# The two normalisations around a layer's routed experts, by halves

## The chip, the cores and the metric

The kernel runs on one core of a Trainium2 chip. The metric is the device time of one execution in microseconds (us), shown as the median of three runs. Engines: PE (TensorE, matmuls and transposes), DVE (VectorE), ACT (ScalarE), POOL (GpSimd) and SP (SyncE, which here only issues DMAs).

## The reference, cut to what matters

Two transformer layers over 1024 tokens of width 128, attending to 6404 context rows. The first layer is attention with 16 heads, then 31 routed experts (the best three a token, gates from a softmax) and a shared one. The second layer is a similarity attention with the context, then 32 routed experts. Each part gets a normalised copy of its input. What the change touches:

```
x   = attention(x) @ Wo + bo + residual
xn  = layernorm(x)                                  # front end of the experts
aff = softmax(xn @ Wr + br); gates = top 3 of aff
res = x + xn + sum_e gates_e * (gelu(xn @ W1_e + B1_e) @ W2_e + B2_e) + shared
xn  = layernorm(res)                                # back end of the experts
Sim = (xn @ w1) + (ctx @ w2) + (xn * w3) @ ctx.T + b_sim
A   = softmax(Sim); hq_hat = A @ ctx; ...
```

`(xn * w3) @ ctx.T + ctx @ w2` is computed as one product: `(xn * w3 + w2) @ ctx.T`. The scaled and shifted rows are here called weighted rows; `xn @ w1` gives the row products.

## The kernel before, in words

Tokens lie as 8 tiles of 128 rows; `x_nat`, `res` and `xn` hold them as [128, 8, 128], `xnT` and `turned` hold them transposed as [128, 1024]. A half is four tiles, which fill one PSUM bank. The engines' programs are written out by hand, one block for each engine, and meet in semaphores; each engine runs its block in order. `link` (line 1320 on) lets DVE wait for an instruction of its own.

Front end. After the 16 heads' last pass, PE turns the attention's rows, multiplies the 8 tiles by `w_o` into banks 2 and 3 (line 819), and raises `attn_ready` once, after the eighth (L821). DVE waits for it (L1443), adds the residual to all 8 tiles in one instruction (L1445) and calls `layernorm` (from L1325): eight statistics (L1328), eight aggregates (L1331), the addition of epsilon (L1333), a wait for ACT's square root (`deviations`, L1114), a reciprocal (L1336) and eight deviations into `xn` (L1338); then `xn_ready` is raised once. Meanwhile PE runs `keep_warm_tiled` (38 products of 512 columns on parts of the array, whose results nobody reads) and four plain `keep_warm` products (L619), then waits for `xn_ready`. `turn` (L603) transposes the eight tiles, ACT copies them half by half into `xnT` (`copy_turned`, L1107), and PE makes the logits (L831) and the first hidden products (L838). DVE and ACT turn logits into gates; PE runs seven `keep_warm` products and then the experts' outputs (L866), of which it needs ACT's gelu (L1232). In the loop, an item (one expert) has two halves: hidden product, gelu, output, and DVE's four gated additions into `res` (L1485). The third output waits for the first addition (`y_read`). SP waits for `attn_ready` before it issues the loads of the first experts' weights (L430).

Back end. After the last item's additions DVE calls `layernorm` on `res` in the same way, then adds the row `bqv_row` to all of `res` (L1500), and, once both halves of `xnT` are copied, makes the weighted rows of all 1024 tokens in one instruction (L1503, into `turned`). POOL waits for those and copies the first tile's 128 columns into `ew` (`stage_ew`, L572). PE runs 27 `keep_warm` products, turns `xn`, makes the row products (L899: eight products of one column, into bank 5, that are read only at the last tile), waits for `ew_staged`, and runs the 13 chunks of the first tile's similarities (`similar`, L909; 512 context rows a chunk), in two banks by turns. ACT copies each chunk to SBUF (L1249), DVE takes its maximum (L1515) and then the row's. Then `co_tile` runs for each of the 8 tiles: PE makes a chunk of the next tile's similarities, turns a chunk of this tile's probabilities (L917) and weighs the context rows with the chunk before (L928).

Of the kernel before, what the change touches and what calls it, by code (L numbers as in the profile page):

```python
# [16 lines left out]
ALU = mybir.AluOpType  # L17
# [3 lines left out]
P = 128  # L21
BANK = 512
TOKENS = 1024
DIM = 128
TT = TOKENS // P
# [14 lines left out]
EPS = 1e-5  # L40
# [87 lines left out]
def build_program(nc, x, ctx_in, mask, wq, bq, wk, bk, wv, bv, wo, bo, ws1, bs1, ws2, bs2, we1, be1, we2, be2,  # L128
                  wr, br, w_sim, b_sim, w_qv, b_qv, gate_w, sh_gate, sh_up, sh_down, rt_gate, rt_up, rt_down, out):
    ctx = ExitStack()  # L130
    with ctx:
# [10 lines left out]
        items0 = experts0 + 1  # L142
# [30 lines left out]
        q_parts = sb("q_parts", [P, 3, TOKENS], BF16)  # L173
# [14 lines left out]
        cols = sb("cols", [P, 16])  # L188
# [12 lines left out]
        stats = sb("stats", [P, TT, 6])  # L201
# [311 lines left out]
        def _(pool):  # L513
# [56 lines left out]
            def stage_ew(q):  # L570
                pool.wait_ge(S["sim_ready"], STEPS * q + 1)
                pool.tensor_copy(ew[:, :], turned[:, bass.ds(q * P, P)]).then_inc(S["ew_staged"], 1)  # L572
            for q in range(TT):
                stage_ew(q)

# [23 lines left out]
        def turn(pe, src, banks):  # L600

            for t in range(TT):
                last = pe.transpose(ps[:, banks + t // 4, (t % 4) * P:(t % 4 + 1) * P], src[:, t, :], ident[:, :])  # L603
                if t % 4 == 3:
                    last.then_inc(S["turn_ready"], 1)

        def wait_turned(pe, n, t):

            if t % 4 == 0:
                pe.wait_ge(S["turn_copied"], 2 * n - 1 + t // 4)  # L610

        @block.tensor
        def _(pe):
# [3 lines left out]
            def keep_warm(bank, n):  # L617
                for _ in range(n):
                    pe.matmul(ps[:, bank, 0:P], ident[:, :], ident[:, :], start=True, stop=True)  # L619

            def keep_warm_tiled():
                a, b = q_parts[:, 0, :], q_parts[:, 1, :]
                for i in range(6):
                    pe.matmul(ps[:, 4 + i % 2, :], a[i % 2 * 64:i % 2 * 64 + 64, 0:P], b[i % 2 * 64:i % 2 * 64 + 64, 0:BANK], start=True, stop=True)
                for i in range(8):
                    pe.matmul(ps[:, 4 + i % 4, :], a[i % 4 * 32:i % 4 * 32 + 14, 0:P], b[i % 4 * 32:i % 4 * 32 + 14, 0:BANK], start=True, stop=True)
                for j in range(3):
                    for i in range(4):
                        pe.matmul(ps[:, 4 + i, :], a[i % 2 * 64:i % 2 * 64 + 64, 0:P], b[i % 2 * 64:i % 2 * 64 + 64, 0:BANK], start=True, stop=False)
                    for i in range(4):  # L630
                        pe.matmul(ps[:, 4 + i, :], a[i * 32:i * 32 + 14, 0:P], b[i * 32:i * 32 + 14, 0:BANK], start=False, stop=True)

            def turn_ctx(s):
                if s >= 2:
# [182 lines left out]
            for t in range(TT):  # L817
                wait_turned(pe, 2, t)
                last = pe.matmul(ps[:, 2 + t // 4, (t % 4) * P:(t % 4 + 1) * P], turned[:, t * P:(t + 1) * P], w_o[:, :],
                                 start=True, stop=True)  # L820
            last.then_inc(S["attn_ready"], 1)  # L821

            keep_warm_tiled()
            keep_warm(7, 4)
            pe.wait_ge(S["xn_ready"], 2)
            turn(pe, xn, 0)
            pe.wait_ge(S["ffn_w_loaded"], 16 * 11)
            for t in range(TT):
                wait_turned(pe, 3, t)  # L830
# [60 lines left out]

            keep_warm(4, 27)
            pe.wait_ge(S["xn_ready"], 3)
            turn(pe, xn, 6)
            for t in range(TT):
                wait_turned(pe, 4, t)
                last = pe.matmul(ps[:, 5, 2 * t:2 * t + 1], xnT[:, t * P:(t + 1) * P], cols[:, 2:3], start=True, stop=True)  # L899
            last.then_inc(S["rc_ready"], 1)  # L900

            def width(c):
                return min(BANK, KEYS - c * BANK)
# [1 line left out]
            def similar(q, c):  # L905

                pe.wait_ge(S["sim_copied"], STEPS * q + c + (2 if c == 0 else 1))
                pe.matmul(ps[:, c % 2, 0:width(c)], ew[:, :], c_T[:, c * BANK:c * BANK + width(c)], start=True, stop=True)\  # L909
                  .then_inc(S["sim_ready"], 1)  # L910
# [24 lines left out]
            pe.wait_ge(S["ew_staged"], 1)  # L935
            for c in range(STEPS):
                similar(0, c)

# [59 lines left out]
            for t in range(TT):  # L998
                if t % 4 == 0:
                    keep_warm(5, 2 + t)  # L1000
                    pe.wait_ge(S["xn_ready"], 4 + t // 4)
                last = pe.transpose(ps[:, 6 + t // 4, (t % 4) * P:(t % 4 + 1) * P], xn[:, t, :], ident[:, :])
                if t % 4 == 3:
                    last.then_inc(S["turn_ready"], 1)
# [88 lines left out]
        def _(act):  # L1093
# [119 lines left out]

            act.sem_inc(S["h_done"], 2)
            copy_turned(turned, 0)
            deviations()
            copy_turned(xnT, 0)
            act.wait_ge(S["lg_ready"], 1)
            act.activation(lg2[:, :, 0:experts0], lg[:, :, 0:experts0], ACT.Exp).then_inc(S["e_ready"], 1)
# [17 lines left out]
            for i in range(items0 // 4):  # L1237
                gelu_items(i)

            deviations()  # L1240
            copy_turned(xnT, 6)

            def width(c):
# [70 lines left out]
        def _(dve):  # L1314
            links = [0]

            def link(ins):

                links[0] += 1
                ins.then_inc(S["chain"], 1)  # L1320
                dve.wait_ge(S["chain"], links[0])
# [114 lines left out]
            for half in range(2):  # L1436
                normalise(half)

            def banks2(b):
                return ps[:, b:b + 2, :].rearrange("p b (t n) -> p (b t) n", n=DIM)  # L1440

            dve.wait_ge(S["attn_ready"], 1)  # L1443
            dve.wait_ge(S["res_ready"], 1)
            link(dve.tensor_tensor(x_nat[:, :, :], banks2(2), res[:, :, :], ALU.add))  # L1445
            dve.sem_inc(S["y_read"], 10)
            layernorm(x_nat)
            E = experts0
            for j in range(5):
                dve.memset(lg[:, :, E + j:E + j + 1], -1.0 - j)  # L1450
# [26 lines left out]
            def add_items(i):  # L1477
                for k in range(4):
                    for half in range(2):
                        n = 8 * i + 2 * k + half  # L1480
                        dve.wait_ge(S["y_ready"], n + 9)
                        dve.wait_ge(S["y_read"], n + 9)
                        for t in range(4):
                            tt = 4 * half + t
                            last = dve.scalar_tensor_tensor(out=res[:, tt, :], in0=ps[:, 2 + half, t * P:(t + 1) * P],  # L1485
                                                            scalar=gates[:, tt, 4 * i + k:4 * i + k + 1], in1=res[:, tt, :],
                                                            op0=ALU.mult, op1=ALU.add)
                        last.then_inc(S["y_read"], 1)
                        if n == 9:
                            dve.wait_ge(S["b2_ready"], 1)  # L1490
                            dve.wait_ge(S["y_read"], n + 11)
                            link(dve.tensor_tensor(res[:, :, :], banks2(6), res[:, :, :], ALU.add))

            for i in range(items0 // 4):
                add_items(i)
            dve.wait_ge(S["y_read"], 2 * items0 + 10)

            layernorm(res)
            link(dve.tensor_tensor(x_nat[:, :, :], res[:, :, :],  # L1500
                                   bqv_row[:, :].rearrange("p (a n) -> p a n", a=1).to_broadcast([P, TT, DIM]), ALU.add))
            dve.wait_ge(S["turn_copied"], 8)
            dve.tensor_scalar(turned[:, :], xnT[:, :], cols[:, 4:5], cols[:, 3:4], ALU.mult, ALU.add)\  # L1503
               .then_inc(S["ew_ready"], 1)
            dve.wait_ge(S["ew_ready"], 1)
            dve.sem_inc(S["pt_copied"], 2)
            dve.sem_inc(S["hq_ready"], 1)
# [20 lines left out]
            for j in range(7):  # L1528
                dve.memset(lg[:, :, experts1 + j:experts1 + j + 1], -1e30 * (j + 1))
                dve.memset(sel8[:, :, 1 + j:2 + j], -1e30 * (j + 1))  # L1530

            def spread_of(src, a, b):
                for t in range(a, b):
                    last = dve.bn_stats(stats[:, t, :], src[:, t, :])
                link(last)

            def variances(a, b):
                norms[0] += 1
                for t in range(a, b):
                    last = dve.bn_aggr(mean_var[:, t, :], stats[:, t, :])  # L1540
                link(last)
                dve.tensor_scalar(rstd[:, 1, a:b], mean_var[:, a:b, 1:2].rearrange("p t a -> p (t a)"), EPS, None, ALU.add)\
                   .then_inc(S["var_ready"], 1)

            normed = [3]

            def deviate(src, a, b, lo, hi):
                normed[0] += 1
                dve.wait_ge(S["std_ready"], normed[0])
                link(dve.reciprocal(rstd[:, 1, a:b], rstd[:, 0, a:b]))  # L1550
                for t in range(lo, hi):
                    last = dve.tensor_scalar(xn[:, t, :], src[:, t, :], mean_var[:, t, 0:1], rstd[:, 1, t:t + 1],
                                             ALU.subtract, ALU.mult)
                last.then_inc(S["xn_ready"], 1)
                dve.wait_ge(S["xn_ready"], normed[0])

            def multiply_co(q):
                cut = slice(q * P, (q + 1) * P)
# [208 lines left out]
```

## Time and profile before

| | us |
|---|---|
| median of 3 runs | 1760.74 |
| lowest and highest run | 1758.61, 1761.64 |
| profiled execution, its own time | 1760.29 |
| its span, first to last instruction | 1758.5 |
| PE busy in the span | 1692.8 (96%) |
| DVE, ACT, POOL busy | 1292.1, 1125.6, 115.8 |
| mean granted clock of TensorE | 0.989 |

Most of the span is the first layer's attention, up to about 1261 us. The first layer's experts take from about 1266 to 1400 us, the similarity attention follows to about 1652, and the second layer's experts end the kernel.
### The profile page before, as it was taken

To read this page: it belongs to the slowest core of one execution; us is meant where nothing else is said; L and a number is where in the kernel's file an instruction comes from. 1 tells how busy PE (TensorE), PEld (TensorE's weight loads), DVE (VectorE), ACT (ScalarE), POOL (GpSimd) and SP (SyncE) were. 2 spreads that over 40 slices of the span, in tenths; PEclk is the share of its full clock that TensorE was granted. 3 is DMA by queue.
4 is the path that set the end of the run, shared out by engine and by line. 5 is a ranking of instruction groups with operands and counts; after the bars stand their busy time and mean duration, and the time that the engine had idled before them with its cause. 6 is when DMAs were issued, how large, how long until landed. Compare 5 with 4: busy or idle time off the path is not lost.

```text
span 1758.5 us, 27795 instructions
## 1 busy us (share of the span) xinstructions
PE 1692.8 (96%) x9954; PEld 719.6 (41%) x9955; DVE 1292.1 (73%) x1823; ACT 1125.6 (64%) x2255; POOL 115.8 (7%) x345
## 2 busy tenths in 40 slices
PE   5799999999999999999999999999999999999796
PEld 3532222222222222222222222332377767777686
DVE  6878888888888888888888888777266666666733
ACT  4467777777777777777777777667743355555332
POOL 0000001000010000000000000000000000000055
PEclk9999999999999999999999999999999999999999
DMA  3141120211202112021120211000211410000433
GB/s 112 31 49 19 23 30 11 34 18 22 30 12 34 14 18 26 4 27 14 18 26 5 27 14 18 4 3 1 88 25 40 124 51 1 1 1 20 126 117 100
DMA packets 57916, 58.93 MB, mean 34 GB/s; under 512 B 14153, under 2 KB 52761, under 8 KB 56169
## 3 DMA queue, kind: packets, MB, share of 16 engines
q1 hardware_dynamic: 53875, 51.10, 15.4%
q0 software_dynamic: 2752, 5.67, 1.0%
q8 instruction: 79, 1.29, 0.3%
q10 hardware_dynamic: 1152, 0.39, 0.2%
q14 instruction: 58, 0.48, 0.1%
HBM read 31.24 MB, written 6.33 MB: 21 GB/s over the span
## 4 chain that ended last, share of the span: by engine, by line
PE 88%; DVE 4%; ACT 3%; DMA 2%; issue 2%; SPq 0%; POOL 0%; POOLq 0%; ACTq 0%; DVEq 0%
PE ps L755 23%; PE ps L748 22%; PE ps L669 19%; PE ps L928 5%; PE ps L909 5%; PE ps L838 3%; PE ps L866 3%; PE ps L917 2%; DMA k_parts<-xs_sorted 1%; PE ps L1066 1%; ACT probs L1192 1%; DVE step_max L1392 1%; PE ps L685 1%; DMA kbufs<-in_ctx_dram 0%; PE ps L777 0%
## 5 line engine op out<-in xcount | busy, mean ns | idle before, releaser
L1392 DVE TENSOR_REDUCE step_max<-ps 128x2 f32<-128x1024 f32 (+1 forms) x832 | 963.3, 1200 | 210.1 <-PE ps L669 210.1
L1192 ACT ACTIVATE probs<-ps 128x512 f32<-128x512 f32 x1632 | 842.3, 604 | 281.8 <-PE ps L748 281.7
L748 PE MATMUL ps<-qbufs,kbufs 78*128 78x512 bf16 x1632 | 498.5, 382 | 3.3 <-ACT probs L1192 1.4
L669 PE MATMUL ps<-kbufs,qbufs 75*128 75x512 bf16 (+1 forms) x1664 | 490.5, 376 | 10.4 <-DVE step_max L1392 6.2
L755 PE MATMUL ps<-probs,v 128*9 128x512 f32 x3264 | 435.2, 595 | 0.0
L748 PEld LDWEIGHTS ps<-qbufs,kbufs 78*128 78x128 bf16 x1632 | 123.9, 96 | 533.3 <-ACT probs L1192 426.0
L669 PEld LDWEIGHTS ps<-kbufs,qbufs 75*128 75x128 bf16 x1664 | 162.0, 98 | 164.2 <-DVE step_max L1392 7.4
L1600 DVE COPY probs<-ps 128x512 f32<-128x512 f32 (+1 forms) x104 | 69.8, 671 | 86.0 <-PE ps L917 85.8
L755 PEld LDWEIGHTS ps<-probs,v 128*9 128x9 f32 x3264 | 49.4, 88 | 168.1 <-ACT probs L1192 143.5
L1249 ACT COPY k_parts<-ps 128x512 f32<-128x512 f32 (+1 forms) x104 | 59.2, 570 | 83.1 <-PE ps L909 82.9
L928 PE MATMUL ps<-kbufs,probs 128*128 128x128 f32 (+1 forms) x816 | 109.0, 277 | 0.1
L909 PE MATMUL ps<-c_T,ew 128*128 128x512 f32 (+1 forms) x208 | 102.4, 583 | 0.6 <-ACT k_parts L1249 0.6
L1485 DVE SCALAR_TENSOR_TENSOR res<-ps,gates,res 128x128 f32<-128x128 f32 x256 | 71.9, 344 | 40.2 <-PE ps L866 40.1
L928 PEld LDWEIGHTS ps<-kbufs,probs 128*128 128x128 f32 (+1 forms) x816 | 99.8, 191 | 1.5 <-DVE probs L1600 0.3
L1232 ACT ACTIVATE probs<-ps,b1s 128x512 f32<-128x512 f32 x64 | 43.9, 687 | 68.4 <-PE ps L838 68.4
L1261 ACT ACTIVATE probs<-k_parts,nmax 128x512 f32<-128x512 f32 (+1 forms) x104 | 73.6, 708 | 16.4 <-DVE nmax L1520 9.4
L866 PEld LDWEIGHTS ps<-kbufs,probs 128*128 128x128 f32 x512 | 67.1, 191 | 29.7 <-issue 29.6
L526 POOL CAST shift_part<-neg_max 128x4 bf16<-128x4 f32 x32 | 5.9, 185 | 1092.9 <-PE ps L748 605.3
L1515 DVE TENSOR_REDUCE chunk_max<-k_parts 128x1 f32<-128x512 f32 (+1 forms) x104 | 68.1, 656 | 4.5 <-ACT k_parts L1249 4.5
L917 PEld LDWEIGHTS ps<-ident,probs 128*128 128x128 f32 (+1 forms) x408 | 49.6, 140 | 50.1 <-issue 25.7
L866 PE MATMUL ps<-kbufs,probs 128*128 128x128 f32 x512 | 67.5, 275 | 0.0
L838 PE MATMUL ps<-xnT,kbufs 128*128 128x512 f32 x128 | 67.3, 610 | 0.0
(275 smaller groups left out, 901.6 us busy)
## 6 DMA issues: line engine op xcount, KB each, us to landing
kbufs<-k_parts SPq DMA_DIRECT2D x45, 306.0 KB
kbufs<-in_L_ffn_We_dram SPq DMA_DIRECT2D x62, 64.0 KB, 1.9
xs_sorted<-zeros POOLq DMA_DIRECT2D x39, 64.5 KB, 2.0
k_parts<-xs_sorted SPq DMA_DIRECT2D x9, 258.0 KB, 3.0
kbufs<-in_ctx_dram SPq DMA_DIRECT2D x2, 1152.0 KB
qbufs<-q_parts SPq DMA_DIRECT2D x96, 24.0 KB
kbufs<-in_ctx_dram SPq DMA_DIRECT2D x2, 1024.0 KB, 9.8
v<-L_ffn_routed_gate_w_dram SPq DMA_DIRECT2D x16, 128.0 KB, 2.5
```

Of the source, the lines that this page charges most:

```text
L669: last = pe.matmul(ps[:, 3 + t, 0:w], qbuf[n % 3][0:ROW_SHIFT, t * P:(t + 1) * P], kbuf[h % 3][0:ROW_SHIFT, s * BANK:s * BANK + w], start= ...
L748: pe.matmul(ps[:, bank_of(place), :], kbuf[(n // 2) % 3][0:ROWS, t * P:(t + 1) * P], qbuf[n % 3][0:ROWS, :], start=True, stop=True).then_i ...
L755: pe.matmul(ps[j * STRIP:j * STRIP + DV, 7, :], v9[:, t, n // 2, :], probs[:, (KT * n + t) % SLOTS, :], start=(t < 4), stop=(t >= KT - 4), ...
L838: pe.matmul(ps[:, half, :], w1s[:, slot, :], xnT[:, half * HALF:(half + 1) * HALF], start=True, stop=True)\
L866: last = pe.matmul(ps[:, 2 + half, t * P:(t + 1) * P], hid[half][:, t * P:(t + 1) * P], w2s[:, slot, :], start=True, stop=True)
L909: pe.matmul(ps[:, c % 2, 0:width(c)], ew[:, :], c_T[:, c * BANK:c * BANK + width(c)], start=True, stop=True)\
L917: last = pe.transpose(ps[0:w, 2 + c % 2, k * P:(k + 1) * P], probs[:, c % 2, k * P:k * P + w], ident[:, :])
L928: last = pe.matmul(ps[:, 4, 0:P], probs[0:w, 2 + c % 2, k * P:(k + 1) * P], c_nat[0:w, 4 * c + k, :], start=(c == 0 and k == 0), stop=(c = ...
L1192: act.activation(probs[:, u % SLOTS, :], ps[:, bank_of(place), :], ACT.Exp, scale=SCALE)\
L1261: act.activation(probs[:, c % 2, 0:w], sims[:, c * BANK:c * BANK + w], ACT.Exp, bias=nmax1[:, 0:1], accum_out=dens[:, c:c + 1]).then_inc(S ...
L1392: dve.tensor_reduce(step_max[:, n % 2, 2 * pair:2 * pair + 2, s], ps[:, 3 + 2 * pair:5 + 2 * pair, 0:w], AX.X, ALU.max)\
L1485: last = dve.scalar_tensor_tensor(out=res[:, tt, :], in0=ps[:, 2 + half, t * P:(t + 1) * P], scalar=gates[:, tt, 4 * i + k:4 * i + k + 1], ...
```

## The change

Both normalisations run by halves of four tiles. `spread_of`, `variances` and `deviate`, which the kernel already had for its last normalisation, move up (with `normed` counting from 1) and replace `layernorm` at both ends. At the front, `attn_ready` is raised after each half of the products with `w_o`, and DVE adds the residual half by half. At the back, the first half's statistics stand between the last two gated additions. PE turns each half when its part of `xn` is there. The tiled warm-up products go; 13 plain ones stand at the front, 22 for 27 at the back. The first tile's weighted rows are made by DVE at once into `ew`, the other 896 columns after them, and the addition of `bqv_row` follows these; POOL stages only tiles 1 to 7. The row products move behind the first tile's similarities.

```diff
 POOL
-            for q in range(TT):
+            for q in range(1, TT):
                 stage_ew(q)
 PE
-            def keep_warm_tiled():
...
+            def turn_rows(bank, first):
+                for t in range(TT):
+                    if t % 4 == 0:
+                        pe.wait_ge(S["xn_ready"], first + t // 4)
+                    last = pe.transpose(ps[:, bank + t // 4, (t % 4) * P:(t % 4 + 1) * P], xn[:, t, :], ident[:, :])
+                    if t % 4 == 3:
+                        last.then_inc(S["turn_ready"], 1)
...
-            last.then_inc(S["attn_ready"], 1)
-            keep_warm_tiled()
-            keep_warm(7, 4)
-            pe.wait_ge(S["xn_ready"], 2)
-            turn(pe, xn, 0)
+                if t % 4 == 3:
+                    last.then_inc(S["attn_ready"], 1)
+            keep_warm(7, 13)
+            turn_rows(0, 2)
...
-            keep_warm(4, 27)
-            pe.wait_ge(S["xn_ready"], 3)
-            turn(pe, xn, 6)
-            for t in range(TT):
-                wait_turned(pe, 4, t)
-                last = pe.matmul(ps[:, 5, 2 * t:2 * t + 1], xnT[:, t * P:(t + 1) * P], cols[:, 2:3], start=True, stop=True)
-            last.then_inc(S["rc_ready"], 1)
+            keep_warm(4, 22)
+            turn_rows(6, 4)
...
             for c in range(STEPS):
                 similar(0, c)
+            wait_turned(pe, 4, 0)
+            wait_turned(pe, 4, 4)
+            for t in range(TT):
+                last = pe.matmul(ps[:, 5, 2 * t:2 * t + 1], xnT[:, t * P:(t + 1) * P], cols[:, 2:3], start=True, stop=True)
+            last.then_inc(S["rc_ready"], 1)
 ACT, at both ends
-            deviations()
+            deviations(0, 4)
+            deviations(4, TT)
 DVE
+            def normalise_halves(src):
+                spread_of(src, 4, TT)
+                variances(4, TT)
+                deviate(src, 0, 4, 0, 4)
+                deviate(src, 4, TT, 4, TT)
...
-            dve.wait_ge(S["attn_ready"], 1)
             dve.wait_ge(S["res_ready"], 1)
-            link(dve.tensor_tensor(x_nat[:, :, :], banks2(2), res[:, :, :], ALU.add))
+            for half in range(2):
+                cut = slice(4 * half, 4 * half + 4)
+                dve.wait_ge(S["attn_ready"], 1 + half)
+                link(dve.tensor_tensor(x_nat[:, cut, :], ps[:, 2 + half, :].rearrange("p (t n) -> p t n", n=DIM), res[:, cut, :], ALU.add))
+                if half == 0:
+                    spread_of(x_nat, 0, 4)
+                    variances(0, 4)
             dve.sem_inc(S["y_read"], 10)
-            layernorm(x_nat)
+            normalise_halves(x_nat)
...
+                        if n == 2 * items0 - 2:
+                            dve.wait_ge(S["y_read"], n + 11)
+                            spread_of(res, 0, 4)
+                            variances(0, 4)
...
-            layernorm(res)
+            normalise_halves(res)
+            dve.wait_ge(S["turn_copied"], 7)
+            dve.tensor_scalar(ew[:, :], xnT[:, 0:P], cols[:, 4:5], cols[:, 3:4], ALU.mult, ALU.add).then_inc(S["ew_staged"], 1)
+            dve.wait_ge(S["turn_copied"], 8)
+            dve.tensor_scalar(turned[:, P:], xnT[:, P:], cols[:, 4:5], cols[:, 3:4], ALU.mult, ALU.add)\
+               .then_inc(S["ew_ready"], 1)
             link(dve.tensor_tensor(x_nat[:, :, :], res[:, :, :],
                                    bqv_row[:, :].rearrange("p (a n) -> p a n", a=1).to_broadcast([P, TT, DIM]), ALU.add))
-            dve.wait_ge(S["turn_copied"], 8)
-            dve.tensor_scalar(turned[:, :], xnT[:, :], cols[:, 4:5], cols[:, 3:4], ALU.mult, ALU.add)\
-               .then_inc(S["ew_ready"], 1)
```

The last normalisation's waits on `xn_ready` rise by two, since both ends now raise it twice.

## Rows read from the trace of the kernel before

**Rows 1.** The chain that ended last, its shares of the span by engine

```profile
PE 88%; DVE 4%; ACT 3%; DMA 2%; issue 2%; SPq 0%; POOL 0%; POOLq 0%; ACTq 0%; DVEq 0%
```

**Rows 2.** Timeline, front end: start us, us, engine, line, operation, count [idle before <-releaser]

```profile
1266.49 2.05 PE L819 MATMUL ps<-w_o,turned 128*128 128x128 f32 x16 [0.24 <-ACT turned L1107]
...
1268.58 1.23 DVE L1445 TENSOR_TENSOR x_nat<-ps,res 128x1024 f32<-128x1024 f32 x1 [3.48 <-PE ps L819]
...
1269.94 1.64 DVE L1328 BATCH_NORM_STATS2 stats<-x_nat 128x6 f32<-128x128 f32 x8
...
1271.62 0.64 DVE L1331 BATCH_NORM_AGGREGATE mean_var<-stats 128x2 f32<-128x6 f32 x8
...
1272.30 0.17 DVE L1333 TENSOR_SCALAR rstd<-mean_var 128x8 f32<-128x8 f32 x1
...
1272.74 0.20 DVE L1336 RECIPROCAL rstd<-rstd 128x8 f32<-128x8 f32 x1 [0.28 <-ACT rstd L1114]
...
1272.98 2.14 DVE L1338 TENSOR_SCALAR xn<-x_nat,mean_var,rstd 128x128 f32<-128x128 f32 x8
...
1275.17 1.09 PE L603 MATMUL ps<-ident,xn 128*128 128x128 f32 x8 [1.66 <-DVE xn L1338]
...
1275.87 1.07 ACT L1107 COPY xnT<-ps 128x512 f32<-128x512 f32 x2 [3.16 <-PE ps L603]
...
1276.60 3.51 PE L831 MATMUL ps<-w_r,xnT 128*128 128x31 f32 x16 [0.33 <-ACT xnT L1107]
...
1279.91 3.75 PE L838 MATMUL ps<-xnT,kbufs 128*128 128x512 f32 x4
...
1285.06 1.06 PE L866 MATMUL ps<-kbufs,probs 128*128 128x128 f32 x8
...
1286.61 1.13 DVE L1485 SCALAR_TENSOR_TENSOR res<-ps,gates,res 128x128 f32<-128x128 f32 x4
...
1288.57 1.05 PE L866 MATMUL ps<-kbufs,probs 128*128 128x128 f32 x8
```

**Rows 3.** Windows: us, busy us of each engine (instructions), granted clock, DMA share, GB/s

```profile
1268.50:1273.50 5.00, 5.00 (x47) 1.91 (x46) 4.40 (x22) 0.21 (x1) 0.00 (x0) 1.00 0.31 79
1273.50:1276.60 3.10, 1.11 (x10) 0.89 (x9) 1.84 (x18) 0.73 (x2) 0.00 (x0) 1.00 0.19 43
1276.70:1283.50 6.80, 6.80 (x21) 4.73 (x22) 3.22 (x7) 3.38 (x5) 0.00 (x0) 0.50 0.01 2
...
1404.80:1408.40 3.60, 2.96 (x26) 2.69 (x25) 2.43 (x4) 1.07 (x2) 0.29 (x1) 1.00 0.76 227
```

**Rows 4.** Timeline, back end, columns as in the front's

```profile
1397.80 2.17 DVE L1485 SCALAR_TENSOR_TENSOR res<-ps,gates,res 128x128 f32<-128x128 f32 x8 [0.63 <-PE ps L866]
...
1398.65 6.19 PE L619 MATMUL ps<-ident 128*128 128x128 f32 x54
...
1406.57 1.95 PE L899 MATMUL ps<-cols,xnT 128*128 128x1 f32 x16 [0.24 <-ACT xnT L1107]
1407.12 0.81 DVE L1503 TENSOR_SCALAR turned<-xnT,cols 128x1024 f32<-128x1024 f32 x1 [0.67 <-ACT xnT L1107]
1407.99 0.29 POOL L572 COPY ew<-turned 128x128 f32<-128x128 f32 x1 [120.19 <-DVE turned L1503]
...
1408.38 11.49 PE L909 MATMUL ps<-c_T,ew 128*128 128x512 f32 x26
...
1420.43 1.10 PE L909 MATMUL ps<-c_T,ew 128*128 128x512 f32 x2 [0.56 <-ACT k_parts L1249]
...
1422.46 0.66 PE L917 MATMUL ps<-ident,probs 128*128 128x128 f32 x4 [0.94 <-ACT probs L1261]
```

**Rows 5.** Forms on the tile x_nat: duration ns min/median/max, first and last start

```profile
L1338 DVE TENSOR_SCALAR xn<-x_nat,mean_var,rstd x16: 339/342/345, 7.8 to 1274.8; 128x128 f32<-128x128 f32 x16
...
L1709 DVE TENSOR_TENSOR x_nat<-ps,x_nat x2: 690/692/693, 1679.1 to 1680.9; 128x512 f32<-128x512 f32 x2
```

**Rows 6.** The page's costliest groups: busy us, mean ns, idle before

```profile
L1515 DVE TENSOR_REDUCE chunk_max<-k_parts 128x1 f32<-128x512 f32 (+1 forms) x104 | 68.1, 656 | 4.5 <-ACT k_parts L1249 4.5
```

More of the change, by code:

```diff
@@ L619, in keep_warm @@
                     pe.matmul(ps[:, bank, 0:P], ident[:, :], ident[:, :], start=True, stop=True)
-            def keep_warm_tiled():
[L622 to L631, printed above, removed]
+            def turn_rows(bank, first):
[5 more added lines that the diff above has]
+                        last.then_inc(S["turn_ready"], 1)
             def turn_ctx(s):
@@ L1000, in _ @@
                     keep_warm(5, 2 + t)
-                    pe.wait_ge(S["xn_ready"], 4 + t // 4)
+                    pe.wait_ge(S["xn_ready"], 6 + t // 4)
                 last = pe.transpose(ps[:, 6 + t // 4, (t % 4) * P:(t % 4 + 1) * P], xn[:, t, :], ident[:, :])
@@ L1238, in _ @@
                 gelu_items(i)
-            deviations()
+            deviations(0, 4)
+            deviations(4, TT)
             copy_turned(xnT, 6)
@@ L1437, in _, with spread_of, variances, deviate @@
                 normalise(half)
+            def spread_of(src, a, b):
+                for t in range(a, b):
+                    last = dve.bn_stats(stats[:, t, :], src[:, t, :])
+                link(last)
+            def variances(a, b):
+                norms[0] += 1
+                for t in range(a, b):
+                    last = dve.bn_aggr(mean_var[:, t, :], stats[:, t, :])
+                link(last)
+                dve.tensor_scalar(rstd[:, 1, a:b], mean_var[:, a:b, 1:2].rearrange("p t a -> p (t a)"), EPS, None, ALU.add)\
+                   .then_inc(S["var_ready"], 1)
+            normed = [1]
+            def deviate(src, a, b, lo, hi):
+                normed[0] += 1
+                dve.wait_ge(S["std_ready"], normed[0])
+                link(dve.reciprocal(rstd[:, 1, a:b], rstd[:, 0, a:b]))
+                for t in range(lo, hi):
+                    last = dve.tensor_scalar(xn[:, t, :], src[:, t, :], mean_var[:, t, 0:1], rstd[:, 1, t:t + 1],
+                                             ALU.subtract, ALU.mult)
+                last.then_inc(S["xn_ready"], 1)
+                dve.wait_ge(S["xn_ready"], normed[0])
+            def normalise_halves(src):
[3 more added lines that the diff above has]
+                deviate(src, 4, TT, 4, TT)
             def banks2(b):
                 return ps[:, b:b + 2, :].rearrange("p b (t n) -> p (b t) n", n=DIM)
-            dve.wait_ge(S["attn_ready"], 1)
             dve.wait_ge(S["res_ready"], 1)
-            link(dve.tensor_tensor(x_nat[:, :, :], banks2(2), res[:, :, :], ALU.add))
+            for half in range(2):
[5 more added lines that the diff above has]
+                    variances(0, 4)
             dve.sem_inc(S["y_read"], 10)
-            layernorm(x_nat)
+            normalise_halves(x_nat)
             E = experts0
@@ L1530, in _ @@
                 dve.memset(sel8[:, :, 1 + j:2 + j], -1e30 * (j + 1))
[L1532 to L1555, printed above, removed]
             def multiply_co(q):
```

## The prediction

> **What bounds the kernel now.** I read the chain that ended last first, then the timeline at the two ends of the first layer's experts, then the windows with the granted clock, and last the forms of single instructions. The chain is 88% TensorE (PE) and only 4% VectorE (DVE) and 3% ScalarE (ACT) [rows 1]: time is won only where PE waits or runs slowly, and the change touches two such places. At the front of the experts, between the last product with w_o and the first logits, the chain leaves PE for DVE: one addition of 1.23 us, statistics 1.64, aggregates 0.64, plus epsilon 0.17, reciprocal 0.20, deviations 2.14 [rows 2]. At their back the same normalisation follows the last weighted addition, then come transposes, copies, weighted rows and the copy to ew, and only then the similarities [rows 4]. Between the two ends PE is busy without a break, at 1.75 us an item half (the outputs of the first half start at 1285.06, of the third at 1288.57, both in [rows 2]), so what the front wins travels on to the back; from 1422.5 on PE is full again, so the back's win travels on to the end.
>
> The windows show a third thing. The granted clock is 1.00 (2.4 GHz) while warm-up products run and in the 3.1 us after them, which hold 1.11 us of PE work, and 0.50 (1.2 GHz) from 1276.7 to 1283.5, that is through the logits and the first hidden products [rows 3]. Those took 3.51 and 3.75 us [rows 2]; at the high clock sixteen thin passes take 1.95 (the row products) and two of 512 columns 1.10 [rows 4]. So these two alone lose about 3.1 us to the clock (3.51 - 1.95 and 3.75 - 2.2): more than the reordering can win there.
>
> **Front end, step by step.** Times are on this trace's axis. The products with w_o run from 1266.49 for 2.05 us [rows 2]; their first half is through at about 1267.6. The first half's addition costs 0.69 (a form of the same shape, [rows 5]), its four statistics 0.86 and four aggregates 0.37 (half of the rows plus a little filling), epsilon 0.17: 2.09. The second half's the same: 2.09. Reciprocal 0.20 and four deviations 1.11 (half of 2.14 plus filling) end the first half. With eleven hand-overs of some 0.04 that is 5.95, so xn's first half stands at 1273.55 and the second, 1.40 later, at 1274.95. Before, all of it stood at 1275.12. So the last half comes only 0.2 us sooner; what is new is that the first half's transposes (half of 1.09) and copy (half of 1.07) are done by then. ACT's square roots, two for one, lie beside DVE's other half. The second half's transposes start at 1275.0, its copy ends near 1276.3, and the logits run from 1275.6 to 1277.4 at the high clock, to about 1279.0 at the low one; before they ended at 1280.1.
>
> **Warm-up products.** 38 tiled ones and 4 plain ones, PE's work from 1268.5 to 1273.5 [rows 3], give way to 13 plain ones. Fifty-four passes take 6.19 us [rows 4], so 26 take 2.98 and end at 1271.5: 2 us sooner. PE then has nothing but transposes until the logits. I let the low stretch move with its causes: it begins 2.0 us sooner (1274.7), since the dense work before it ends that much sooner, and ends 1.1 us sooner (1282.4), since the dense hidden products start 1.1 us sooner (1278.8 for 1279.9). The four hidden passes then fall almost wholly into it and end at 1282.5 (3.75 us, as in the row), the 14 passes of the next warm-up add 1.6, and the outputs start at 1284.1 for 1285.06: **0.95 us** won. What the low clock will do here no row can say. The bounds: if it covers logits, hidden products and the whole warm-up behind them, that warm-up takes 3.2 for 1.6 and 0.7 is lost; if it never falls, the logits end at 1277.4, 2.7 us sooner, and the third outputs, which wait for the first gated addition (6.51 us after the logits, for 1.13 us [rows 2]) start at 1285.1 for 1288.57: 3.5 us. I take 0.95, nearer to the lower end, because the row of this very stretch is at half clock and the change leaves PE idler there, not busier. SP's wait on the first attn_ready now ends 1 us sooner; its twelve weight loads are issued sooner and nobody waits for them.
>
> **Back end.** The first half's statistics, aggregates and epsilon (0.86 + 0.37 + 0.17, with hand-overs 1.55) now stand on DVE between the last two weighted additions. No PE product waits for the last addition; only the second half's normalisation does. From 1397.80: addition 1.13, the 1.55, addition 1.13 (half of the 2.17 plus filling), the second half's 1.55, reciprocal 0.20 and deviations 1.11 with hand-overs: xn's first half at 1404.5, its second at 1405.9, against 1405.2 for all before. Later by 0.7, and yet the path is shorter: the first half's transposes and copy are done at 1405.85, DVE makes ew straight from xnT in 0.34 (a 128x128 form, [rows 5]) by 1406.3, while PE turns the second half until about 1406.5. Similarities start there instead of at 1408.4, since the row products (1.95), the wide multiplication (0.81) and POOL's copy (0.29) no longer stand before them: **1.9 us** sooner. The second half's copy on ACT ends before its first copy of similarities is due.
>
> DVE has moved work, 896 columns of weighted rows (0.72) and the addition of bqv_row (1.23, the form of the front's addition), standing before the first chunk maximum, which starts some 1.05 us late; a maximum takes 0.66 on the mean [rows 6] and a chunk comes every 0.88 (11.49 us in 26 passes [rows 4]), so the 13 chunks leave about 0.2 each to catch up. No cost; without that slack it would be 1.05. The queue that pays is PE's: the row products now stand between the first similarities and those of the second tile. Before, PE idled there: the second tile's first similarity began 0.56 after the end of the first tile's, for POOL's copy, and the first probabilities were turned at 1422.46, 2.6 us after that end, for ACT's table load and exponential. Row products 1.95 plus a similarity 1.10 make 3.05: **0.45 us** over this cover, paid once, by the turn and by ACT's copy of that similarity. (Nothing if the overlap of passes takes it; 1.4 if ACT's order passes the whole delay on.) Net at the back: 1.45, between 0.5 and 1.9. The 5 warm-up products fewer there (27 to 22) end at 1403.7, before xn's first half, so they hold nobody up.
>
> **Sum.** 0.95 + 1.45 = 2.4 us. The profiled execution took 1760.29, so 1757.9; its time is 0.45 below the median shown, 1760.74, and I compare with the median: 2.8 us, 0.16%. About 0.2%, 3.5 us, is what a measurement of this kernel can tell from no change.
>
> **Rivals.**
> **The clock stays high at the front.** For it: a longer pause of the same kind after warm-up products, from 1404.8 to 1408.4, went by at 1.00 [rows 3]. Against it: at this place it fell after less idling than there will be. It gives 3.5 + 1.45: 1755.3. Chance 0.18.
> **The clock falls at the back.** This one ends slower. The warm-ups there end at 1403.7 and PE does only transposes until 1406.5, and the first similarities are at PE's own pace (26 passes without a break, [rows 4]). A low stretch as long as the front's, 6.8 us, costs half of it, 3.4: 0.95 + 1.45 - 3.4 is 1.0 us lost, 1761.3. It decides as soon as over 4.8 us of similarities run at 0.50. Against it: a pause with transposes and thin row products passed at 1.00 before. The Trainium skill, TensorE: Matmul & The Clock Gate, Part 4, says that transposes do not count as a busy PE the way other products do. By that rule both pauses of the changed kernel are idle ones, and the time is that of this rival; the trace neither agrees nor speaks against it, since no stretch of transposes alone is in it. Chance 0.13.
> **The front wins nothing.** The low stretch reaches into the warm-up before the outputs, and the halves only shift idling: 1758.8. It has 0.15 of the forecast's chance below, and lies in its own range, 1756.4 to 1760.0.
>
> **How the numbers follow.** The forecast's case has 0.62, with 0.18 and 0.13 for the two rivals and 0.07 for the rest (a back end that passes on the whole delay, or something unseen that costs over 3.5 us). The range from 1755.4 to 1760.9 reaches to the high clock's time and nearly to the falling one's, and leaves out 0.2. Faster by over 0.2% (below 1757.2): the first rival's 0.18 and 0.20 of the forecast's 0.62, together 0.38. Slower by over 0.2%: 0.05. Within: 0.57.
>
> **What would show it.** Right: xn's first half about 1.4 us ahead of the second at both ends; logits over about 1 us sooner and at 0.50 for most of their time; first similarities 1.9 us nearer to the last weighted additions; row products in a gap of 2.6 us, and the first turn of probabilities some 0.45 later against the similarities' end. Wrong: a front end at 1.00 throughout (then the first rival's gain), similarities at 0.50, or chunk maxima that are still late when the row maximum is due.

## The result and the profile after

The changed kernel takes 1757.68 us (median of 13 runs, 1754.67 to 1759.82); the kernel before, timed beside it, 1760.74 (13 runs, 1757.61 to 1761.64). The ratio is 0.9984, with a 95% interval from 0.9976 to 0.9991: some 2.8 us faster, with 1.6 and 4.2 as the interval's ends. The profiled execution is the slowest of the 13, 1759.82 us, only 0.47 below the profiled one of before. Why it is so slow is the main thing to learn here.

The front end in the timeline of the changed kernel, columns as in [rows 2]; L816 are the products with w_o, L1477 the residual's additions, L619 warm-ups, L1458 deviations, L626 transposes, L827 logits, L834 the first hidden products, L862 the outputs:

```profile
1266.58 2.05 PE L816 MATMUL ps<-w_o,turned 128*128 128x128 f32 x16 [0.24 <-ACT turned L1103]
...
1267.84 0.69 DVE L1477 TENSOR_TENSOR x_nat<-ps,res 128x512 f32<-128x512 f32 x1 [2.65 <-PE ps L816]
...
1268.46 3.07 PE L619 MATMUL ps<-ident 128*128 128x128 f32 x26
...
1269.97 0.68 DVE L1477 TENSOR_TENSOR x_nat<-ps,res 128x512 f32<-128x512 f32 x1
...
1272.40 1.11 DVE L1458 TENSOR_SCALAR xn<-x_nat,mean_var,rstd 128x128 f32<-128x128 f32 x4
...
1273.57 0.97 PE L626 MATMUL ps<-ident,xn 128*128 128x128 f32 x4 [2.04 <-DVE xn L1458]
1273.76 1.11 DVE L1458 TENSOR_SCALAR xn<-x_nat,mean_var,rstd 128x128 f32<-128x128 f32 x4
...
1274.93 1.12 PE L626 MATMUL ps<-ident,xn 128*128 128x128 f32 x4 [0.39 <-DVE xn L1458]
...
1275.84 3.46 PE L827 MATMUL ps<-w_r,xnT 128*128 128x31 f32 x16
...
1279.11 3.76 PE L834 MATMUL ps<-xnT,kbufs 128*128 128x512 f32 x4
...
1284.87 1.06 PE L862 MATMUL ps<-kbufs,probs 128*128 128x128 f32 x8
...
1288.38 1.05 PE L862 MATMUL ps<-kbufs,probs 128*128 128x128 f32 x8
```

xn's first half stands at 1273.5 and the second at 1274.9, as forecast. The first hidden products start 0.8 us sooner than in [rows 2], and yet the third outputs, at 1288.38, only 0.19 (0.28 when the 0.09 is taken off by which this execution comes later to the w_o products). The windows of the same execution say where it went (us, busy us of PE, PEld, DVE, ACT, POOL with instructions, granted clock, DMA share, GB/s):

```profile
1268.50:1273.70 5.20, 3.16 (x29) 2.97 (x28) 4.81 (x26) 0.41 (x2) 0.00 (x0) 1.00 0.36 94
1273.80:1284.00 10.20, 9.81 (x35) 7.35 (x34) 5.71 (x33) 5.41 (x7) 0.00 (x0) 0.50 0.01 2
...
1407.00:1410.20 3.20, 3.20 (x5) 1.12 (x4) 2.35 (x3) 1.17 (x2) 0.00 (x0) 0.50 0.91 266
1410.40:1419.40 9.00, 9.00 (x24) 3.24 (x23) 6.67 (x10) 5.72 (x10) 0.00 (x0) 1.00 0.43 126
```

The clock is at 0.50 from 1273.8 to 1284.0, 3.4 us longer than before [rows 3]: from the first half's transposes into the warm-up ahead of the outputs. And it falls a second time, in the first similarities, where [rows 3] show none. The back end's timeline (L1520 gated additions, L1538 the weighted rows of the first tile, L900 similarities, L1554 chunk maxima, L932 row products, L908 the turn of probabilities):

```profile
1397.62 1.13 DVE L1520 SCALAR_TENSOR_TENSOR res<-ps,gates,res 128x128 f32<-128x128 f32 x4 [0.62 <-PE ps L862]
...
1398.46 5.08 PE L619 MATMUL ps<-ident 128*128 128x128 f32 x44
...
1400.18 1.12 DVE L1520 SCALAR_TENSOR_TENSOR res<-ps,gates,res 128x128 f32<-128x128 f32 x4
...
1402.94 1.11 DVE L1458 TENSOR_SCALAR xn<-res,mean_var,rstd 128x128 f32<-128x128 f32 x4
...
1404.31 1.12 DVE L1458 TENSOR_SCALAR xn<-res,mean_var,rstd 128x128 f32<-128x128 f32 x4
...
1405.50 0.34 DVE L1538 TENSOR_SCALAR ew<-xnT,cols 128x128 f32<-128x128 f32 x1
...
1406.34 13.10 PE L900 MATMUL ps<-c_T,ew 128*128 128x512 f32 x26 [0.20 <-ACTq L1249]
...
1408.94 0.69 DVE L1554 TENSOR_REDUCE chunk_max<-k_parts 128x1 f32<-128x512 f32 x1 [0.27 <-DVE x_nat L1542]
...
1419.27 1.84 PE L932 MATMUL ps<-cols,xnT 128*128 128x1 f32 x16
...
1420.97 1.10 PE L900 MATMUL ps<-c_T,ew 128*128 128x512 f32 x2
...
1422.02 0.66 PE L908 MATMUL ps<-ident,probs 128*128 128x128 f32 x4
```

Every instruction stands where the change puts it. Counted from the first warm-up at the back, the similarities start at 7.88 us for 9.73 [rows 4], 1.85 sooner, but take 13.10 for 11.49, and so the first turn of probabilities comes 23.56 us after that warm-up for 23.81: 0.25 won.

So in this one execution the two ends won about half a microsecond (0.28 at the front, 0.25 up to that turn), where the median won 2.8. One profile could not settle what the change does; each experiment gives one more.

### The profile page after: what moved, and what is told of

Its sections match the earlier page's. It is cut to its first block, busy times and chain, and to the rows that moved or that the text cites. A ratio compares the mean times of both kernels' runs of the same rounds, so it can differ in the third digit from the quotient of the medians.

```text
span 1758.1 us, 27746 instructions
## 1 busy us (share of the span) xinstructions
PE 1695.0 (96%) x9925; PEld 721.6 (41%) x9925; DVE 1293.4 (74%) x1829; ACT 1125.3 (64%) x2257; POOL 115.0 (7%) x344
## 4 chain that ended last, share of the span: by engine, by line
PE 88%; DVE 4%; ACT 2%; DMA 2%; issue 2%; SPq 0%; POOL 0%; POOLq 0%; ACTq 0%; DVEq 0%
PE ps L752 23%; PE ps L745 22%; PE ps L666 19%; PE ps L919 5%; PE ps L900 5%; PE ps L834 3%; PE ps L862 3%; PE ps L908 2%; PE ps L1062 1%; DMA k_parts<-xs_sorted 1%; ACT probs L1188 1%; DVE step_max L1390 1%; PE ps L682 1%; DMA kbufs<-in_ctx_dram 0%; PE ps L774 0%
## 5 line engine op out<-in xcount | busy, mean ns | idle before, releaser
L900 PE MATMUL ps<-c_T,ew 128*128 128x512 f32 (+1 forms) x208 | 104.0, 592 | 0.2 <-ACTq L1249 0.2
L1520 DVE SCALAR_TENSOR_TENSOR res<-ps,gates,res 128x128 f32<-128x128 f32 x256 | 72.0, 344 | 40.8 <-PE ps L862 40.8
L862 PEld LDWEIGHTS ps<-kbufs,probs 128*128 128x128 f32 x512 | 67.1, 192 | 29.7 <-issue 29.6
L1554 DVE TENSOR_REDUCE chunk_max<-k_parts 128x1 f32<-128x512 f32 (+1 forms) x104 | 68.1, 656 | 3.4 <-ACT k_parts L1247 3.1
L908 PEld LDWEIGHTS ps<-ident,probs 128*128 128x128 f32 (+1 forms) x408 | 49.6, 140 | 49.2 <-issue 25.8
L862 PE MATMUL ps<-kbufs,probs 128*128 128x128 f32 x512 | 67.5, 275 | 0.0
L834 PE MATMUL ps<-xnT,kbufs 128*128 128x512 f32 x128 | 67.3, 610 | 0.0
```

The source lines that it names most:

```text
L834: pe.matmul(ps[:, half, :], w1s[:, slot, :], xnT[:, half * HALF:(half + 1) * HALF], start=True, stop=True)\
L862: last = pe.matmul(ps[:, 2 + half, t * P:(t + 1) * P], hid[half][:, t * P:(t + 1) * P], w2s[:, slot, :], start=True, stop=True)
L908: last = pe.transpose(ps[0:w, 2 + c % 2, k * P:(k + 1) * P], probs[:, c % 2, k * P:k * P + w], ident[:, :])
```

## The experiments

Two distances measure the ends in every profile. **F** goes from the transposes ahead of the w_o products to the first warm-up at the back; it holds the front end and the experts' loop (before: 1265.15 to 1398.65, 133.50). **B** goes from that warm-up to the first tile's last weighing, the row of 14 weighing passes in the chain that ended last (before: 1448.02, so 49.37). The rows of before at which F begins and B ends:

```profile
1265.15 1.09 PE L603 MATMUL ps<-ident,xn 128*128 128x128 f32 x8 [0.43 <-DVE xn L1432]
...
1448.02 1.83 PE ps L928 x14
```

All profiles, with what the granted clock did (a fall is a stretch at 0.50, given with its length in us):

| profile | front, its clock | F | back, its clock | B |
|---|---|---|---|---|
| before, the profile above | old, 0.50 for 6.8 us | 133.50 | old, 1.00 | 49.37 |
| b1_before_again | old, 1.00 | 131.33 | old, 0.50 for 6.8 | 52.63 |
| b2_before_again | old, 0.50 for 6.8 | 133.43 | old, 0.50 for 3.4 | 50.95 |
| e1_back_only | old, 1.00 | 131.32 | new, 1.00 | 47.68 |
| e2_front_only | new, 0.50 for 6.8 | 132.22 | old, 1.00 | 49.37 |
| after, the profile above | new, 0.50 for 10.2 | 133.22 | new, 0.50 for 3.4 | 49.29 |
| a1_after_again | new, 0.50 for 10.2 | 133.40 | new, 1.00 | 47.67 |
| e3_front_filled | filled, 1.00 | 130.04 | new, 1.00 | 47.67 |
| e4_back_filled | new, 0.50 for 10.2 | 133.26 | filled, 1.00 | 47.67 |
| e5_both_filled | filled, 1.00 | 130.05 | filled, 1.00 | 47.67 |
| e6_rc_before | new, 0.50 for 6.8 | 132.21 | row products ahead, 0.50 for 6.8 | 52.16 |
| e7_front_before | 21 warm-ups, 0.50 for 3.4 | 130.58 | new, 1.00 | 47.68 |
| e8_old_front_longer | old, 7 more warm-ups, 1.00 | 131.34 | old, 0.50 for 3.4 | 51.05 |
| e9_filled_rc_before | filled, 1.00 | 130.04 | filled, row products ahead, 1.00 | 48.90 |

Where the clock stays at 1.00 throughout, the distances of one code repeat to 0.02 us, and with a low stretch of one length to 0.2. Whole times do not: ahead of F, where all 14 ran the same code, the transposes start anywhere from 1263.35 (e6) to 1266.90 us (e9). That is why F and B are compared.

**Each end alone.** The theory was that both ends win by themselves, 0.95 and 1.45; the rivals were that one of them carries it all. The first kernel takes the front back to the old code (warm-ups, one attn_ready, one normalisation), the second the back:

```diff
 e1_back_only
-            keep_warm(7, 13)
-            turn_rows(0, 2)
+            keep_warm_tiled()
+            keep_warm(7, 4)
+            pe.wait_ge(S["xn_ready"], 2)
+            turn(pe, xn, 0)
...
-            normalise_halves(x_nat)
+            layernorm(x_nat)
 e2_front_only
-            keep_warm(4, 22)
-            turn_rows(6, 4)
+            keep_warm(4, 27)
+            pe.wait_ge(S["xn_ready"], 4)
+            turn(pe, xn, 6)
...
-            normalise_halves(res)
+            layernorm(res)
```

> The front end as before, the back end as changed. If the two ends win by themselves, as the prediction had it: the similarities start about 1.9 us nearer to the last gated additions than before, the first turn of probabilities 1.45 nearer, and the median is 1.0 to 1.5 us below the kernel before (0.9991 to 0.9994); an execution whose clock falls in the first similarities gives 1.6 of it back. If the front carries the gain, the median is within 0.3 us of before.

Measured: 0.9985, interval 0.9975 to 0.9995. The new back alone gives what the whole change gives, and more than the 0.9991 to 0.9994 expected of it, which the interval still holds. In its profile the clock stayed at 1.00 at both ends, and its front, the old one, shows that the old front need not fall (window of e1's front):

```profile
1271.00:1286.00 15.00, 12.36 (x81) 9.33 (x78) 11.11 (x64) 6.90 (x10) 1.10 (x7) 1.00 0.11 27
```

Its back in the timeline (L913 similarities, L945 row products, L921 turn):

```profile
1403.21 11.48 PE L913 MATMUL ps<-c_T,ew 128*128 128x512 f32 x26 [0.20 <-ACTq L1261]
1414.53 1.84 PE L945 MATMUL ps<-cols,xnT 128*128 128x1 f32 x16
1416.23 1.10 PE L913 MATMUL ps<-c_T,ew 128*128 128x512 f32 x2
1417.29 0.66 PE L921 MATMUL ps<-ident,probs 128*128 128x128 f32 x4
```

The products and the next similarity overlap with their neighbours, and the turn comes 2.60 us after the end of the first similarities; before it came 2.59 after. At 1.00 B is 1.70 shorter: 49.37 with the old back, 47.67 or 47.68 with the new.

> The front end as changed, the back end as before. Prediction: 0.95 us below before (0.9995), with the low clock over the logits and the first hidden products, and the third outputs about 1 us sooner. If a low stretch that begins sooner also lasts longer, as in the profile of the changed kernel (from 1273.8 to 1284.0), 0.3 us or nothing. If the clock lets the front go, 2 us or more.

Measured: 0.9993, interval 0.9984 to 1.0002. No difference that the runs can tell from nothing; the interval holds the 0.9995 expected. Its F, with a fall of 6.8 us, is 1.28 below that of before with the same length of fall.

**Filling the pauses.** Is it the clock that holds the front back, or the gates' chain, or the weights? A fill makes TensorE work almost until xn is there, and again between the halves:

```diff
-            def turn_rows(bank, first):
+            def turn_rows(bank, first, warm_bank=0, warm=0):
                 for t in range(TT):
+                    if t == 4:
+                        keep_warm(warm_bank, warm)
...
 e3_front_filled
-            keep_warm(7, 13)
-            turn_rows(0, 2)
+            keep_warm(7, 21)
+            turn_rows(0, 2, 7, 3)
 e4_back_filled
-            keep_warm(4, 22)
-            turn_rows(6, 4)
+            keep_warm(4, 24)
+            turn_rows(6, 4, 4, 3)
```

> The changed kernel with 21 warm-up products for 13 at the front and 3 more between the two halves' transposes, so that TensorE idles for under 0.3 us at a time there. If the low clock is what holds the front's gain back: granted clock 1.00 through logits and hidden products, logits over at about 1277.4 (1279.3 in the changed kernel's profile), third outputs at about 1285.1 (1288.4), median 2 to 3 us below the changed kernel, ratio to before about 0.9970. If the front is held by something else (the gates' chain on VectorE and ScalarE, or weights that come late), the clock is high and the median stays within 0.5 us of the changed kernel's.

Measured: 0.9970, interval 0.9959 to 0.9980, median 1755.17: 2.5 us below the changed kernel's, as expected, though the two intervals overlap a little (0.9976 to 0.9980). Window and timeline of the front in its profile (L829 logits, L836 hidden products, L864 third outputs):

```profile
1268.00:1284.50 16.50, 15.62 (x111) 12.78 (x109) 13.52 (x78) 6.58 (x11) 1.10 (x7) 1.00 0.13 33
```

```profile
1267.90 4.85 PE L619 MATMUL ps<-ident 128*128 128x128 f32 x42
...
1273.50 0.83 PE L619 MATMUL ps<-ident 128*128 128x128 f32 x6
...
1274.86 1.92 PE L829 MATMUL ps<-w_r,xnT 128*128 128x31 f32 x16
1276.62 1.96 PE L836 MATMUL ps<-xnT,kbufs 128*128 128x512 f32 x4
...
1284.56 1.13 PE L864 MATMUL ps<-kbufs,probs 128*128 128x128 f32 x8 [0.17 <-DVE res L1522]
```

Logits and hidden products take 1.92 and 1.96 for 3.46 and 3.76, and the third outputs now wait for VectorE's first gated addition, as the prediction's first rival had it. F is 130.04.

> The changed kernel with 24 warm-up products for 22 at the back and 3 more between the two halves' transposes. If the pauses there let the clock fall: 1.00 through the first similarities, 26 passes of them in 11.5 us for 13.1, and a median 0.5 to 1.6 us below the changed kernel, as not every execution has that fall. If the fall comes whatever TensorE did just before, the clock is at 0.50 for some of the similarities again, in one look or in the spread of the times, and the median is that of the changed kernel.

Measured: 0.9987, interval 0.9978 to 0.9996, no better than the changed kernel; the 0.5 us or more expected did not come. Its back was at 1.00, but so it was in four of the five profiles of the new back without this fill; there was little left to win.

**Both fills, and only a part of the front's.**

```diff
 e5_both_filled
-            keep_warm(7, 13)
-            turn_rows(0, 2)
+            keep_warm(7, 21)
+            turn_rows(0, 2, 7, 3)
...
-            keep_warm(4, 22)
-            turn_rows(6, 4)
+            keep_warm(4, 24)
+            turn_rows(6, 4, 4, 3)
 e7_front_before
-            keep_warm(7, 13)
+            keep_warm(7, 21)
```

> The changed kernel with the warm-up products of both fills. If the clock is what holds the gain back at the front, and now and then at the back: 1.00 at both ends, from the first transposes before w_o to the third outputs 19.9 us and from the first warm-up at the back to the end of the first tile's last weighing 49.5 us, as in the profiles with a high clock; ratio to before 0.9965 to 0.9970, no slower than the front's fill alone. If the fill at the back is of no use or in the way, ratio 0.9970 or above.

Measured: 0.9966, interval 0.9954 to 0.9978; median 1754.5, 6 runs from 1753.46 to 1755.07. It is the fastest version here, though not told apart from the front's fill alone. The distances came as expected: 19.89 us to the third outputs, and B's 47.67 with the weighing's own 1.83 are 49.5.

> The changed kernel with 21 warm-up products for 13 at the front and none between the halves' transposes. If it is enough that TensorE works until xn's first half is there: 1.00 over the logits, and the ratio to before of the full fill, 0.9970. If the pause between the halves matters as well: 0.50 over some of the logits and hidden products in the look, and a ratio between the changed kernel's 0.9984 and 0.9970.

Measured: 0.9974, interval 0.9964 to 0.9983. In its profile the clock held through the transposes and logits and fell in the hidden products:

```profile
1268.00:1277.40 9.40, 8.44 (x74) 8.01 (x74) 6.84 (x41) 3.06 (x6) 0.00 (x0) 1.00 0.23 56
1277.60:1280.80 3.20, 3.20 (x5) 1.44 (x5) 2.91 (x6) 1.80 (x3) 0.00 (x0) 0.50 0.00 0
```

It cost 0.54 in F against the full fill. The longer warm-up does most of the work; what the pause between the halves is worth beyond it, the intervals do not tell apart.

**Does the old front win by more warm-ups?**

```diff
 the kernel before
             keep_warm_tiled()
-            keep_warm(7, 4)
+            keep_warm(7, 11)
```

> The kernel before with 11 plain warm-up products for 4 behind the tiled ones, which fills its pause at the front. If the old front falls to the low clock in some executions and loses 2.3 us by it (23.42 us from the first transposes to the third outputs in its profile, 21.16 in the kernel with the old front and the new back): 1.00 in the look, 21.2 us, and a ratio of 0.9990 to 0.9995. If the tiled products already hold the clock in nearly every execution: within 0.3 us of before.

Measured: 0.9998, interval 0.9989 to 1.0007, while its profile shows the front at 1.00 and F at 131.34. The interval holds both expectations, 0.9990 to 0.9995 and no change, so this run does not decide between them; up to 1.9 us stay open.

**The row products.** Their place was one part of the back's change.

```diff
+            for t in range(TT):
+                wait_turned(pe, 4, t)
+                last = pe.matmul(ps[:, 5, 2 * t:2 * t + 1], xnT[:, t * P:(t + 1) * P], cols[:, 2:3], start=True, stop=True)
+            last.then_inc(S["rc_ready"], 1)
             pe.sem_inc(S["sim_ready"], 1)
...
-            wait_turned(pe, 4, 0)
-            wait_turned(pe, 4, 4)
-            for t in range(TT):
-                last = pe.matmul(ps[:, 5, 2 * t:2 * t + 1], xnT[:, t * P:(t + 1) * P], cols[:, 2:3], start=True, stop=True)
-            last.then_inc(S["rc_ready"], 1)
```

> The changed kernel with the row products where they were, ahead of the similarities. By the prediction, moving them behind saves their 1.95 us less the overlap with the second half's copy, and costs 0.45: here the first similarity starts 1.4 to 1.6 us later against xn's second half, and the first tile's weighing ends 1.0 to 1.3 us later than in the changed kernel at the same clock. If the row products behind the similarities cost as much as they save, it ends at the same distance, within 0.3 us.

Measured: similarities at 9.74 us, B 52.16; but the clock was at 0.50 from 1404.3 to 1411.1, so B can't be set against the changed kernel's at 1.00. Against the old back with a fall of the same length (b1_before_again, 52.63) it is 0.47 shorter. Its twin has both fills:

> The changed kernel with both fills (so that the clock should be high) and with the row products ahead of the similarities again. By the prediction the move saves most of 1.95 us ahead of the similarities and gives 0.45 back behind them: from the first warm-up at the back, similarities at about 9.3 to 9.5 us (7.88 with the row products behind), and the first tile's last weighing 1.0 to 1.5 us later than with them behind (47.67). If the pause behind the similarities does not hide the products, the weighing ends within 0.3 us of 47.67.

```profile
1404.46 1.89 PE L896 MATMUL ps<-cols,xnT 128*128 128x1 f32 x16
1406.21 11.49 PE L906 MATMUL ps<-c_T,ew 128*128 128x512 f32 x26
...
1420.29 0.66 PE L914 MATMUL ps<-ident,probs 128*128 128x128 f32 x4 [0.94 <-ACT probs L1260]
```

At 1.00 (L896 row products, L906 similarities, L914 turn; first warm-up at 1396.94) the similarities start at 9.27 and B is 48.90. Moving the row products so saves 1.39 and gives 0.16 back: 1.23 of the back's 1.70. The halves and the weighted rows made at once are worth the other 0.47 (49.37 to 48.90): the row products start right behind the second half's transposes, 7.52 us after the first warm-up; before, they wait for the first half's copy and start at 7.92. In both kernels the similarities follow the row products at once, so with those ahead the way to `ew` held nobody up (in [rows 4] POOL's copy ended at 1408.28, inside the row products).

**More profiles of the unchanged kernels.**

> The kernel before, unchanged, looked at once more. If its front falls to the low clock in some executions only: from the first transposes to the third outputs 23.4 us with the fall, 21.2 without. If always: 23.4. At the back, 49.4 us without a fall and 51.0 with one.

> As the look before: the kernel before, unchanged. 21.2 or 23.4 us at the front, 49.4 or 51.0 at the back.

> The changed kernel, unchanged, looked at once more. If its front falls in every execution, since TensorE idles there for longer: 22.1 to 23.2 us from the first transposes to the third outputs, never 19.9. At the back 47.7 us without a fall, 49.3 with one.

In these two profiles the kernel before has its front at 1.00 once and at 0.50 once, and a fall at the back both times, once of 6.8 us, twice the length expected. Windows of b1_before_again, front and back:

```profile
1269.00:1285.00 16.00, 13.52 (x102) 9.04 (x101) 11.93 (x72) 6.20 (x9) 0.05 (x1) 1.00 0.14 34
1405.60:1412.20 6.60, 6.60 (x13) 3.45 (x14) 1.42 (x3) 1.22 (x3) 0.29 (x1) 0.50 0.86 259
```

The changed kernel's second profile has the front at 0.50 for 10.2 us again and the back at 1.00. So for the old front and for both backs the clock is no property of the kernel: one and the same code falls in one execution and not in the next. What can differ is how often. Only the new front without more warm-ups fell each time.

## Why the prediction came out as it did

It gave 1757.9 us for a median of 1757.68, but that is luck: the front's term came to about nothing, the back gave about as much more, and the sum hid both.

- **DVE's halves** came as worked out: xn's halves at 1273.5 and 1274.9 (forecast 1273.55 and 1274.95), at the back 1404.1 and 1405.4 (1404.5 and 1405.9, in an execution whose last additions come 0.2 sooner). At 1.00 F falls from 131.33 to 130.04, so the halves are worth 1.3 us at the front.
- **The front's 0.95 is the step that failed.** It let the low stretch move with its causes, to begin 2.0 and end 1.1 us sooner. In the profile of the changed kernel it began 2.9 sooner and ended 0.5 later, and F fell by 0.28. All five profiles of the new front without more warm-ups fell, for a mean F of 132.86; of the old front's four, two fell, for a mean of 132.39. By these means the new front is half a microsecond worse; e2's timed runs leave it anywhere from 2.8 us better to 0.4 worse. So what the halves win, 1.3 us, the low clock takes back, about all of it. That the shorter warm-up is the reason is shown by the fills (e3, e5, e7); that the old front falls less often than the new is only suggested, by four profiles and five. From the last warm-up to the logits, TensorE has only transposes for 3.1 us in the old front (1273.52 to 1276.60) and for 4.3 in the new (1271.53 to 1275.84); with 2.1 us, in e7, the fall still came, later and for 3.4 us.
- **The back's 1.45** was too small: 1.70 at 1.00. Its 1.9 for the similarities' start was right (1.85); the 0.45 for the row products behind them was mis-sized: the first turn pays nothing (2.60 for 2.59), and 0.16 comes later. The chunk maxima that start late do catch up, as argued.
- **The first rival**, a clock that stays high at the front, was priced at 3.5 us there; F goes from 133.50 to 130.04, 3.46, once the pause is filled. It was the way to win more, not what this change does. Of those 3.46 the old front's low clock alone is 2.17 (133.50 against 131.33): at 1.00 the third outputs wait for the gated addition, and not all of the 3.1 that PE loses comes through.
- **The second rival**, a fall at the back, happened in the profiled execution for 3.4 us and cost 1.62 (13.10 for 11.48). Against it the prediction held that the old pause passed at 1.00. That was one execution: in three of five profiles the old back falls too, to a B of 50.95 to 52.63. The new back falls in one of five; the means over the profiles are 50.67 and 48.00. The median's gain is thus the back's: 1.70 of order, and, as far as ten profiles can say, another microsecond from falling less often. A reason would be that the thin row products no longer lengthen the pause (3.5 us from the last warm-up to the similarities before, 2.8 now). The new back did fall in e6, which has the row products ahead and no fill, but one profile does not show it.
- **The transposes.** The Trainium skill, TensorE: Matmul & The Clock Gate, Part 4, has it that transposes do not count as other products do. By that, the prediction said, both pauses are idle ones and the time is the second rival's. At the front the clock fell; but the new back's pause, with nothing but transposes in it, passed at 1.00 in four profiles of five, so that step from the rule to a fall did not hold there. The prediction also held that no stretch of transposes alone was in the trace of before. That was misread: the 3.1 us ahead of the logits in [rows 3] are one. The clock fell behind it there, and in b1_before_again the same stretch passed at 1.00.

Open stays how often each end falls in the long run: the profiles are few. The runs that are only timed show no clock for one stretch, but each has a mean granted clock over the whole execution, into which low stretches elsewhere go as well. With the back filled these means average 0.9868 (11 runs), with the front filled 0.9898 (8 runs, timed beside them). As an estimate from the span, 0.001 is 3.5 us at 0.50, so the front's fill takes away some 10 us of low clock in the mean of its runs; the five profiles without it had 6.8 to 10.2. For the kernel before the average is 0.9878 (30 runs beside them), with the new back alone 0.9892 and with the new front alone 0.9869 (11 each). That fits an old back that falls more often than the new, and an old front that falls less often, but these differences are no more than two standard errors.

## What to carry to other kernels

Shortening a chain between two stretches of matmuls can lengthen the time in which TensorE does little, so warm-up work is sized to the moment when the next operand really arrives, and not to the old chain less its gain. Before a term is taken from a granted clock in one profile, profile the same program two or three times; compare distances inside the kernel at one clock, where they repeat to a few hundredths of a microsecond at 1.00. Products that nobody waits for soon belong into a pause that the engine has anyway, not ahead of work that others wait for: here that gave 1.23 us.

## What the runs showed of the hardware

Two executions of one unchanged program differ by 2.2 us at the front (F of 131.33 and 133.50) and by up to 3.3 at the back (B of 49.37 and 52.63) while their granted clocks differ there. The old front's warm-ups, 38 tiled products of 64 and 14 rows and four plain ones, did not always hold the clock over the 3.1 us behind them: the old front fell in two of four profiles.
